# TensorE's program of all strips written in line, the other engines' programs left as a loop

## What was changed

TensorE's body is called once for each of the 107 iterations in Python, so that its program has no loop. The other four engines keep `iterations`, with the loop of 21 turns. The body itself, its order and its waits are untouched; the strip numbers in them are constants now.

```diff
@@ -228,6 +228,10 @@
             for g in range(MAIN_TO, NSTRIP + LONGEST + 1):
                 body(g // SLOTS, g % SLOTS)
 
+        def iterations_in_line(body):
+            for g in range(NSTRIP + LONGEST + 1):
+                body(g // SLOTS, g % SLOTS)
+
         def strip(turn, phase, behind):
             return turn * SLOTS + (phase - behind)
 
@@ -1189,7 +1193,7 @@
                 times_v(turn, phase)
                 conv1_b(turn, phase, 1)
 
-            iterations(pe, body)
+            iterations_in_line(body)
```

## The computation

```python
# window attention on 8x8 windows (64 tokens of 96 channels, 4 heads of 16)
xw = x in windows                                  # (windows, 64, 96)
xn = (xw - mu) / sqrt(var + EPS) * ln_w
q, k, v = heads(xn @ qkv_w.T + qkv_b)
scores = einsum('bhnd,bhmd->bhnm', q, k) / sqrt(16) + bias
o = einsum('bhnm,bhmd->bhnd', softmax(scores), v) @ proj_w.T + proj_b
x = x + o back in image order
# gated 1x1 convolution, 3x3 convolution on edge-padded rows, leaky relu, residual
a, b = split(conv1x1(x, cw1) + cb1)
y = conv3x3(pad_edge(a * sigmoid(b)), cw2) + cb2
return x + where(y >= 0, y, 0.1 * y)
```

## Where the time went without the edit

| what | us |
|---|---|
| median of 3 runs (2112.62 to 2113.18) | 2112.71 |
| the profiled execution's own time | 2124.21 |
| span of the profile | 2122.2 |
| PE busy in it | 2009.7 (95%) |
| DVE busy | 1491.6 (70%) |
| POOL busy | 1131.0 (53%) |
| ACT busy | 1052.5 (50%) |
| share of the chain that ended last: PE / issue | 93% / 4% |

### Profiler output for the unedited kernel

One profiled execution on the slowest core, in us unless ns is written; L12 is line 12 of the kernel. 1 busy time (PEld: TensorE's weight loads), 2 busy tenths in 40 slices (PEclk: granted clock), 3 DMA queues, 4 the chain that ended last, 5 costly groups with the idle time before them and its releaser, 6 DMA issues.

```text
span 2122.2 us, 61724 instructions
## 1 busy us (share of the span) xinstructions
PE 2009.7 (95%) x25558; PEld 1461.5 (69%) x25558; DVE 1491.6 (70%) x3195; ACT 1052.5 (50%) x2123; POOL 1131.0 (53%) x868
## 2 busy tenths in 40 slices
PE   5899999999999999999999999999999999999998
PEld 3577667676676766767767667676676766767776
DVE  5877667676676766767767667676676766767762
ACT  4555445454454544545545445454454544545551
POOL 2555556464555555555555546565555545545653
PEclk7999999999999999999999999999999999999999
DMA  2133223232232322323232323232233322323324
GB/s 85 43 88 95 74 81 88 74 94 73 76 93 75 90 78 77 91 73 89 78 85 81 88 80 87 74 94 75 75 88 80 88 78 79 88 72 93 94 71 111
DMA packets 100239, 174.96 MB, mean 82 GB/s; under 512 B 56227, under 2 KB 56678, under 8 KB 99846
## 3 DMA queue, kind: packets, MB, share of 16 engines
q1 hardware_dynamic: 99974, 170.71, 29.9%
HBM read 31.54 MB, written 28.31 MB: 28 GB/s over the span
## 4 chain that ended last, share of the span: by engine, by line
PE 93%; issue 4%; DVE 1%; DMA 1%; SPq 1%; ACT 1%; POOL 0%; POOLq 0%; DVEq 0%; ACTq 0%
PE psum L1137 37%; PE psum L971 9%; PE psum L928 6%; PE psum L1083 4%; PE psum L1023 4%; PE psum L916 4%; PE psum L992 4%; PE psum L1008 4%; PE psum L1049 4%; PE psum L1035 3%; PE psum L1085 3%; PE psum L1084 3%; PE psum L902 2%; PE psum L1065 2%; PE psum L1066 2%
## 5 line engine op out<-in xcount | busy, mean ns | idle before, releaser
L833 POOL TENSOR_TENSOR max_diag<-row_max,consts 128x768 bf16<-128x768 f32 x192 | 289.3, 1523 | 489.4 <-DVE row_max L643 489.2
L1137 PE MATMUL psum<-y_a,w_a 128*96 128x384 f32 x1728 | 417.9, 369 | 21.8 <-issue 17.0
L1137 PE MATMUL psum<-y_b,w_b 128*96 128x384 f32 x1728 | 367.0, 348 | 0.0
L1137 PEld LDWEIGHTS psum<-y_a,w_a 128*96 128x96 f32 x1728 | 271.8, 172 | 120.3 <-issue 92.6
L843 POOL TENSOR_TENSOR x_l<-x,x_h 96x768 fp32r<-96x768 f32 x96 | 173.6, 1808 | 264.5 <-ACT x_h L480 264.5
L643 DVE TENSOR_REDUCE row_max<-psum 128x12 f32<-128x768 f32 x192 | 183.8, 957 | 176.4 <-PE psum L971 167.8
L1137 PEld LDWEIGHTS psum<-y_b,w_b 128*96 128x96 f32 x1728 | 280.7, 165 | 25.9
L869 POOL TENSOR_TENSOR x<-x,positive 96x384 f32<-96x384 f32 x192 | 193.0, 1005 | 168.8 <-DVE x L735 168.8
L653 DVE RECIPROCAL r_sum<-psum 128x384 f32<-128x384 f32 x96 | 245.5, 2558 | 41.1 <-PE psum L1035 41.1
L471 ACT ACTIVATE e_sb<-psum 128x768 f32<-128x768 f32 x192 | 155.8, 812 | 211.2 <-PE psum L1023 211.2
L506 ACT ACTIVATE positive<-psum 96x384 f32<-96x384 f32 x192 | 93.4, 487 | 276.5 <-PE psum L1137 276.5
(11 more groups left out here) (107 smaller groups left out, 4340.5 us busy)
## 6 DMA issues: line engine op xcount, KB each, us to landing
y_b<-y_a SPq DMA_DIRECT2D x96, 367.5 KB, 3.4
x_in<-in_x SPq DMA_DIRECT2D x96, 288.0 KB, 3.0
out<-x SPq DMA_DIRECT2D x96, 288.0 KB, 2.6
y_a<-y_low SPq DMA_DIRECT2D x96, 122.5 KB, 2.7
y_b<-y_low SPq DMA_DIRECT2D x96, 122.5 KB, 2.6
y_c<-y_low SPq DMA_DIRECT2D x96, 122.5 KB, 2.4
y_c<-y_low SPq DMA_DIRECT2D x96, 122.4 KB, 2.3
y_c<-y_low SPq DMA_DIRECT2D x96, 122.2 KB, 2.3
```

Of the source, the lines that this page charges most:

```text
L833: nc.gpsimd.tensor_tensor(max_diag[:, r, :], row_max[:, r].unsqueeze(2).broadcast_to([128, 12, N]), samepos[:, :].unsqueeze(1).broadcast_t ...
L1137: mm = nc.tensor.matmul(bank(BK_CONV2[j], slice(0, C), slice(0, HALF)), weights, rhs, start=(m == 0), stop=(m == 2 * TAPS + 2))
```

## Timing with the edit

Faster: a run takes 6.2% less time than it did.

The median fell from 2112.94 us (4 runs, 2112.62 to 2114.22) to 1982.22 us (4 runs, 1980.62 to 1985.60), by 130.7 us. The ratio is 0.938, with a 95% interval of 0.937 to 0.940. Measured beside each other in a later session on one chip, the two kernels took 2119.2 and 1980.3 us, a ratio of 0.934 (0.931 to 0.937), 138.9 us apart. The profiled execution took 1985.60 us, with a span of 1983.6 us against 2122.2 us before.

The account below looks back on a forecast made before the run. TensorE was taken to bound the loop; its 20 jumps back at 6.98 us each (3.6 us gaps, 3.3 us slower products) made 139.6 us, and 2112.71 - 139.6 gave 1973.1 us. Predicted: 1973 us, between 1963 and 1995.

Parts of the forecast that it names:

- TensorE bounds the loop, and its gaps are its own jumps: In TensorE's loop of 21 turns: no gap inside a turn; "issue" gaps at the 20 jumps back, 72.7 us in all.
- A jump costs its gaps and as much again in slow products: At each jump back of TensorE's loop: 6.98 us, 3.6 us of it gaps and 3.3 us slower products behind the gap.
- The code comes anew at each turn, and one long program asks for no more: Code queue: its 4.16 MB suggest the loop's code is probably fetched anew each turn already, so straight code needs no more.
- 67 bytes an instruction: Code queue of the kernel before: 4.16 MB for the span over 61724 instructions executed.
- The other engines' own jumps would cost a few tenths of a us a turn at the upper end: Loops kept on the other engines: their jumps may hold TensorE up by a few tenths of a us a turn.
- The way to a slower kernel, code that cannot keep up over 2000 us: TensorE's straight code fetched too slowly, a stall every 2.5 strips: near 2,238 us; chance of slower by over 0.2%: 0.04.
- The sum: All 20 jumps of TensorE's loop removed at 6.98 us each, 139.6 us, taken from 2112.71 us: 1973.1 us.

## Looking back

### Why the prediction was right, and 9 us too low

The main cause of the measured gain: TensorE's loop of 21 turns jumped back 20 times over four strips of code, and each jump cost about 7 us: the branch instruction itself took 3.35 to 3.87 us of TensorE's sequencer, and the products behind it ran at half clock for 6.8 or 10.2 us. Written in line, the program has no such jump, and the kernel is 130.7 us faster (138.9 us in a later session).

**TensorE bounds the loop, and its gaps are its own jumps: right.** Between 110 and 1940 us of the span TensorE was busy 1757.3 of 1830 us before and 1829.98 after, with its strips 20.0 us apart in both. With two turns of 40 iterations, so one jump, the kernel took 1985.7 us; with seven turns of 12, six jumps, 2024.2 us; with 20 jumps 2119.2 us; without one 1980.3 us, all on one chip. That is 5.4, 7.3 and 6.95 us a jump (the first only roughly, as executions of one kernel spread over 5 us). The loop of 40 iterations a turn still computed the values it waits for from the turn number in 80 of 107 iterations, and ran without a gap outside its jump; so this arithmetic, the one other thing that the change took away, costs nothing that shows.

**A jump costs its gaps and as much again in slow products: right.** The gaps are 3.6 us of it. Behind a jump the granted clock was at the lower of its two levels (1.2 of 2.4 GHz): the same product took 0.53 us there and 0.33 us ahead of the gap. In the trace of the kernel before, the lower level lasted 6.8 us in 14 and 10.2 us in 6 of the 20 cases, 7.8 us on average; at half clock that is an estimated 3.9 us, less the share of it that falls into a gap, where the forecast had 3.3 us. The mean clock over the profiled execution rose from 0.954 to 0.990, and after 110 us it is 1.00 to within 50 us of the end. A reader who priced the jumps by idle time alone, 72.7 us in the waits, would have forecast little more than half of the gain.

**The code comes anew at each turn, and one long program asks for no more: right, and it asks for less.** The code queue moved 4.16 MB before and 3.31 MB after, 0.85 MB / 20 = 42 KB less for each jump, while the number of products is the same. (The forecast's 67 bytes an instruction held those 42 KB a jump; without the jumps it is 3.31 MB / 61450 = 54 bytes.) Twenty short loops placed in the written-out program, jumping back over the 19 instructions just executed, took 2007.7 us against 2009.8 us for the same work without jumps, and as little code traffic; their taken branches took 0.21 to 0.36 us. Each of the 20 long branches ended 1.3 to 1.5 us after a 16 KB code transfer that had started inside it. So the price is one of landing on code that is no longer at hand; the profile itself names no releaser for the gap, only "issue". The Trainium skill ("Runtime: NRT & Kernel Launch", section "Instruction fetch mechanics") says that code is brought ahead in sequence, and that a taken branch to a place outside the window held forces a fetch of that place before execution goes on. The trace agrees: one code transfer inside each long branch, with 2.5 to 3.1 us of first gap, and no gap at the short one. The Trainium skill ("Advanced Engine Details and Errata", section "Control Flow Timing") puts a compare-and-branch at about 108 ns. Here a taken one took 208 to 359 ns at a short distance and 3.35 to 3.87 us at a long one on TensorE, and 45 to 67 ns on the other engines, and these measurements decide.

**The other engines' own jumps would cost a few tenths of a us a turn at the upper end: this did not happen.** They kept their loops, and TensorE ran 1000 of 1000 us without a gap. Their branches took no more than 0.07 us each in the trace of the kernel before, with turns of 53 to 161 instructions against TensorE's 2173, and VectorE, busy 774.9 of those 1000 us, had room.

**The way to a slower kernel, code that cannot keep up over 2000 us: it did not come.** Written-out code kept TensorE busy 1829.98 of the 1830 us.

**The sum was the step that was off, by its base.** It took 20 jumps at 6.98 us, 139.6 us, from the timed median of 2112.71 us, giving 1973.1 us; 1982.2 us were measured. The 6.98 us, by which a turn is longer than four strips, had been read from a profiled execution that itself took 2124.21 us, 11.5 us longer than the timed ones. Against that execution's own time the sum would have been 2124.21 - 139.6 = 1984.6 us, and the profiled execution after took 1985.6 us. In the later session, where the kernel before took 2119.2 us, it would have given 1979.6 us, and 1980.3 us were measured. So the price of a jump held where it was read, and it was taken from the time of other executions; by the timed medians of the first session a jump is worth 130.7 / 20 = 6.5 us. The range reached up to 1995 us for delays by the other engines' jumps, which did not come; that the 9 us from the base fell inside it is luck.

What made the timed executions of the kernel before shorter in the first session is open. They are the exception: in two later sessions the same kernel took 2119.2 and 2119.9 us (14 runs, none below 2115.24). The idea that the lower clock behind a jump lasts shorter in them found no support: a second trace, of a 2119 us execution, had the same mix of long and short stretches, nearly the same gaps (70.8 us in 40, against 72.7) and 86.93 us a turn against 86.98. No execution of 2113 us was traced.

### What to carry to other kernels

When the engine that bounds a kernel runs a long loop, look in its waits for "issue" that comes as often as the loop has jumps back, and price a jump by the length of a turn against the work in it, not by the idle time, since slow products behind the gap can be half of it. Write that engine's program in line, or make its turns longer; a short inner loop (19 instructions here), and loops whose branch the trace shows to be cheap, can stay; where between 19 and 2173 instructions a turn a jump on TensorE becomes dear was not tried. The trace's record of the branch instruction tells which loop's jump is dear: about 3.6 us for a jump of TensorE's long loop, and 0.04 to 0.07 us for one of the other engines' loops. Take the price and the time that it is subtracted from out of the same execution.

### What the runs showed of the hardware that was not expected

A jump back on TensorE cost 5.4 to 7.3 us when it went over 4 to 40 iterations and nothing that can be seen in the time when it went over one pass of the softmax sums. Its branch took 3.3 to 4.0 us in all 47 long jumps traced, with 4, 12 and 40 iterations a turn alike, and in each of them a 16 KB code transfer started 0.9 to 1.6 us into the branch. The stall is not always one gap: with turns of four and of twelve iterations a second gap, 0.2 to 1.9 us, followed some products later, and with the single jump there was none; in the 44 of 46 cases in which it was over 0.25 us it ended 1.2 to 1.6 us after the next code transfer had landed. After a first gap of 2.5 to 3.1 us the granted clock stayed at its lower level for 6.8 or 10.2 us in all 20 cases of both traces of the kernel before, and for 3.4 us behind the single jump. The other four engines jumped back over 53 to 161 instructions in 0.04 to 0.07 us.
